# Edge scores as two-row matmuls in four strips, with outer products moved to ScalarE and written-out orders, in an attention and state-space kernel on 8 cores

## The edit

- The score tiles L and R have 98 used rows: query and key row of type k stand in rows 32k and 32k+1. One tensor of rows of both kinds comes from one product; both tiles are made from it by ScalarE with a scale and a bias for each row (VectorE made the right one before, against an indicator loaded from memory).
- The scores of type k are one matmul of 2 rows x 128 columns in its own PSUM bank. The masks are four matmuls of 128 columns. The maximum over types is one instruction over four banks.
- Outer products: ScalarE makes those of units 4-7 and 9-15 (before 11-15), VectorE 0 and 8 (before 0, 2, 8, 9, 10), GpSimd 1, 2, 3 (before 1, 3, 4, 5, 6, 7).
- The cap of the norm of batch 1 goes into its input weights, and no second scaled triangle is made. Two casts of batch 1 go to ScalarE. The last weighting is halved between GpSimd and VectorE, and a weighting waits for two scans where it waited for four.
- The waits ahead of the weight folds, the banks of the row products and of the convolution, and the orders of all four engines change; the orders are written out as lists.

```diff
-KROW = 64
+KROW = 4
+QUAD = 32
+RROWS = QUAD * (TYPES - 1) + 2
-ACT_UNITS = 11
+ACT_FIRST = (4, 9)
-        bank = [ctx.enter_context(nc.psum_tensor(f"bank{i}", [P, 512], F32)) for i in range(8)]
+        scored = ctx.enter_context(nc.psum_tensor("scored", [P, TYPES, 512], F32))
+        bank = [scored[:, i, :] for i in range(TYPES)] + [ctx.enter_context(nc.psum_tensor(f"bank{i}", [P, 512], F32))[:] for i in range(TYPES, 8)]
@@ masks into the banks, and scores (TensorE)
-                for half in range(2):
-                    mm(bank[S_BANK[half]][:, S_COLS[b]], ident_bf[:], NM[:, b, half].rearrange("p k j -> p (k j)"), True, False)
+                for k in range(TYPES):
+                    mm(bank[k][:, S_COLS[b]], ident_bf[:], NM[:, b, k, :], True, False)
             def scores(n):
-                b = n % B
-                if n in folds:
-                    folds[n](1)
                 pe.wait_ge(s["l_ready"], n + 1)
-                for half in range(2):
-                    pe.wait_ge(s["r_ready"], 2 * n + half + 1)
-                    mm(bank[S_BANK[half]][:, S_COLS[b]], L[:, b, :], r_half(R, b, half), False, True).then_inc(s["s_product"], 1)
+                pe.wait_ge(s["r_ready"], n + 1)
+                for k in range(TYPES):
+                    own = slice(QUAD * k, QUAD * k + 2)
+                    x = mm(bank[k][:, S_COLS[n % B]], L[own, n % B, :], R[own, n % B, :], False, True)
+                x.then_inc(s["s_product"], 1)
@@ maximum over types (VectorE); its right_rows is gone
-            def edge_half(n, half):
-                v.wait_ge(s["s_product"], 2 * n + half + 1)
-                nc.vector.tensor_reduce(ES[:, n, half * HALF:(half + 1) * HALF],
-                                        bank[S_BANK[half]][:, S_COLS[n % B]].rearrange("p (k j) -> p j k", k=TYPES), AX.X, ALU.max
+            def edges(n):
+                v.wait_ge(s["s_product"], n + 1)
+                nc.vector.tensor_reduce(ES[:, n, :], scored[:, :, S_COLS[n % B]].rearrange("p k j -> p j k"), AX.X, ALU.max
                                         ).then_inc(s["es_ready"], 1)
@@ tiles (ScalarE)
             def left_rows(n):
                 act.wait_ge(s["rows_product"], n + 1)
-                a_(L[0:TYPES, n % B, :], bank[R_BANK[n % B]][0:TYPES, 0:S], ACT.Identity, bias=row_bias[0:TYPES, n:n + 1]).then_inc(s["l_ready"], 1)
+                a_(L[0:RROWS, n % B, :], bank[C_BANK[n % B]][0:RROWS, ROW], ACT.Identity, bias=left_bias[0:RROWS, n:n + 1],
+                   scale=left_scale[0:RROWS, 0:1]).then_inc(s["l_ready"], 1)
+            def right_rows(n):
+                act.wait_ge(s["rows_product"], n + 1)
+                a_(R[0:RROWS, n % B, :], bank[C_BANK[n % B]][0:RROWS, ROW], ACT.Identity, bias=right_bias[0:RROWS, n:n + 1],
+                   scale=right_scale[0:RROWS, 0:1]).then_inc(s["r_ready"], 1)
@@ start of ScalarE's list
-            act.wait_ge(s["ind_zeroed"], 1)
-            act.dma_start(RI[KROW:LROWS, B, :], ind[KROW:LROWS]).then_inc(s["ind_loaded"], 16)
-            for b in range(B):
-                act.dma_start(RI[0:TYPES, b, :], ind[0:TYPES]).then_inc(s["ind_loaded"], 16)
@@ outer products
         def e_engine(u):
-            if u >= ACT_UNITS:
+            if ACT_FIRST[u // UPB] <= u:
                 return "act"
-            return "dve" if u in (0, 2, 8, 9, 10) else "pool"
+            return "dve" if u in (0, 8) else "pool"
+            def outer_states(b, a):
+                ...
+                for n in (a, a + 1):
+                    o = E[:, ACT_FIRST[b]:(b + 1) * UPB, :].rearrange("p u (g n c) -> p (u g) n c", n=NST, c=CG)[:, :, n, :]
+                    a_(o, XN[:, b, (ACT_FIRST[b] - b * UPB) * GU * CG:].rearrange("p (g c) -> p g c", c=CG), ACT.Copy, scale=BT[:, b, n:n + 1]
+                       ).then_inc(s["e_act_ready"], 1)
@@ ScalarE's list in the scan stage, an excerpt
+            outer_states(0, 8)
+            upper(0)
+            turned(1)
+            keep_rows(0)
+            outer_states(0, 10)
+            ...
+            outer_states(0, 14)
+            upper(2)
+            keep_weights(0)
+            upper(3)
+            first_part(1)
+            outer_states(1, 0)
+            outer_states(1, 2)
+            upper(4)
+            outer_states(1, 4)
+            outer_states(1, 6)
+            upper(5)
```

More of the change, by code:

```diff
@@ L436, in context @@
                 mm(bank[C_BANK[n % B]][:, 0:S], U[:, n, :], PT[:, n, :], False, True).then_inc(s["context_product"], 1)
[L438 to L452, removed]
             def condition(b):
-                mm(bank[CONV_BANK[b]][:, 0:DI], steps, TE[:, b, :], True, False)
+                pe.wait_ge(s["te_ready"], 1)
+                pe.wait_ge(s["u_ready"], SLOTS - B + b + 1)
+                mm(conv(b), steps, TE[:, b, :], True, False)
             def convolve(b):
+                if b == 0:
+                    pe.wait_ge(s["win4_ready"], TAPS)
+                    pe.wait_ge(s["x1_padded"], 1)
                 pe.wait_ge(s["x1_ready"], b + 1)
                 for k in range(TAPS):
-                    x = mm(bank[CONV_BANK[b]][:, 0:DI], X1[:, b, k:k + S], WIN4[:, k, :], False, k == TAPS - 1)
+                    x = mm(conv(b), X1[:, b, k:k + S], WIN4[:, k, :], False, k == TAPS - 1)
                 x.then_inc(s["conv_product"], 1)
@@ L572, in project_out @@
                     x.then_inc(s["out_product"], 1)
[L575 to L578, removed]
+            third_part(0)
+            first_rows(0)
+            second_rows(0)
+            third_rows(0)
+            first_rows(1)
+            third_part(1)
+            edge_masks(0)
+            value_tokens(0, 0)
+            scores(0)
+            second_rows(1)
+            third_rows(1)
@@ new lines, in _ @@
+            value_tokens(1, 0)
+            value_tokens(0, 1)
+            value_tokens(0, 2)
+            value_tokens(1, 1)
+            edge_masks(1)
+            value_tokens(1, 2)
+            scores(1)
+            values(0)
+            turn(0)
+            kept_context(1)
+            kept_context(0)
+            values(1)
+            context(0)
+            edge_masks(2)
+            first_rows(2)
+            third_part(2)
+            second_rows(2)
+            turn(1)
+            third_rows(2)
@@ new lines, in _ @@
+            context(1)
+            value_tokens(2, 0)
+            value_tokens(2, 1)
+            value_tokens(2, 2)
+            third_part(3)
+            scores(2)
+            first_rows(3)
+            second_rows(3)
+            third_rows(3)
+            step_fold(0)
+            value_tokens(3, 0)
+            values(2)
+            step_fold(1)
+            edge_masks(3)
+            final_fold(0)
+            scores(3)
+            final_fold(1)
+            turn(2)
+            value_tokens(3, 1)
@@ new lines, in _ @@
+            value_tokens(3, 2)
+            kept_context(2)
+            context(2)
+            values(3)
+            first_rows(4)
+            third_part(4)
+            second_rows(4)
+            edge_masks(4)
+            turn(3)
+            third_rows(4)
+            kept_context(3)
+            context(3)
+            value_tokens(4, 0)
+            value_tokens(4, 1)
+            scores(4)
+            first_rows(5)
+            value_tokens(4, 2)
+            third_part(5)
+            gain(0)
@@ new lines, in _ @@
+            second_rows(5)
+            gain(1)
+            edge_masks(5)
+            values(4)
+            third_rows(5)
+            value_tokens(5, 0)
+            value_tokens(5, 1)
+            value_tokens(5, 2)
+            kept_context(4)
+            turn(4)
+            scores(5)
+            offsets(0)
+            context(4)
+            values(5)
+            third_part(6)
+            first_rows(6)
+            offsets(1)
+            second_rows(6)
+            third_rows(6)
+            value_tokens(6, 0)
@@ new lines, in _ @@
+            edge_masks(6)
+            value_tokens(6, 1)
+            kept_context(5)
+            scores(6)
+            turn(5)
+            context(5)
+            value_tokens(6, 2)
+            kept_context(6)
+            third_part(7)
+            values(6)
+            first_rows(7)
+            second_rows(7)
+            third_rows(7)
+            value_tokens(7, 0)
+            turn(6)
+            value_tokens(7, 1)
+            edge_masks(7)
+            context(6)
+            scores(7)
@@ L579, in _ @@
             condition(0)
[L580 to L583, removed]
             convolve(0)
[L585 to L588, removed]
+            value_tokens(7, 2)
             turn_convolved(0)
-            context(SLOTS - 1)
+            values(7)
             gate(0)
             project(0)
+            kept_context(7)
+            turn(7)
@@ L593, in _ @@
+            stay_warm(WARM[4], 1)
+            turn_decay(0)
+            context(7)
+            condition(1)
+            turn_products(0)
             convolve(1)
```

(360 more changed lines are left out.)

430 lines of the change are left out of this document (213 added, 217 removed).

## The program it belongs to

```python
q_base = elu(lin(q_encoding, w_qin, b_qin))
for t in range(4):
    cmd = lin(q_base, w_qt[t], b_qt[t]);  xc = x_ctx * mask
    x_joint = concat([x_loc, xc, lin(x_loc, w_pl) * lin(xc, w_pc)])
    q = lin(x_joint, w_q, b_q)
    k = lin(x_joint, w_k, b_k) * lin(cmd, w_pk, b_pk)
    v = lin(x_joint, w_v, b_v) * lin(cmd, w_pv, b_pv)
    for i in 1..4:                       # edge types
        s = (q @ w1[i])[:, :, None] + (k @ w2[i])[:, None, :]
        edge_score += where(adj == i, s, 0)
    e = leaky_relu(edge_score, 0.2);  logits = where(adj > 0, e, -9e15)
    x_ctx = lin(concat([xc, softmax(logits) @ v]), w_mu, b_mu)
x = x + lin(concat([x_loc, x_ctx]), w_cb, b_cb)

xr, gate = split(x @ W_in.T);  xc = silu(causal_conv(xr + t_emb));  xn = layernorm(xc)
Bm, Cm, dt = split(xn @ W_xproj.T);  dt = tanh(dt @ W_dt.T + b_dt) * 0.01
Ad = 1 + dt * A;  Bd = Bm * min(norm(xn), 1)
h = clip(h * Ad + Bd * xn, -10, 10)      # scan over 128 tokens, 16 states x 256 channels
x = x + (Cm . h + D * xn) * silu(gate) @ W_out.T
```

## The kernel as it stood

| | |
|---|---|
| Time, median of 3 runs | 100.03 us (99.45 to 100.33) |
| Profiled execution, slowest core (core 4): span | 98.9 us (its own time: 100.73 us) |
| Spans of the eight cores | 95.1 to 98.9 us |
| Mean granted TensorE clock, core 4 | 0.982 |
| PE busy (matmuls) | 89.5 us (90%) |
| PE weight loads | 68.7 us (69%) |
| DVE (VectorE) busy | 72.6 us (73%) |
| ACT (ScalarE) busy | 38.1 us (39%) |
| POOL (GpSimd) busy | 42.6 us (43%) |
| Chain that ended last | PE 60%, DVE 25%, issue 6%, ACTq 6% |

### Its profile

The page is one execution under the profiler, slowest core; times in us unless marked ns, Lnnn a source line. Parts: engine busy times, 40 slices in busy tenths (PEclk is TensorE's granted clock), DMA queues, the critical chain, the costliest instruction groups (busy, mean ns, idle before and its releaser), DMA issues.

```text
span 98.9 us, 1908 instructions; the slowest of 8 cores (95.1 to 98.9 us)
## 1 busy us (share of the span) xinstructions
PE 89.5 (90%) x669; PEld 68.7 (69%) x669; DVE 72.6 (73%) x230; ACT 38.1 (39%) x108; POOL 42.6 (43%) x70
## 2 busy tenths in 40 slices
PE   6996999999998999999999898997959779999960
PEld 2434488788887899888788667886837468787730
DVE  5013314787787898878667799789999999559971
ACT  1400004443534434353424663453239776234100
POOL 7300100000095000000003239999999999659920
PEclk9999579999999999999999999999999999999999
DMA  2899984000000000000000000000000000000001
GB/s 40 143 254 256 306 265 184 7 0 0 3 0 0 3 0 7 0 0 0 0 0 0 7 0 0 0 3 0 0 0 10 0 0 0 0 7 0 0 0 53
DMA packets 1683, 3.83 MB, mean 39 GB/s; under 512 B 221, under 2 KB 1006, under 8 KB 1674
## 3 DMA queue, kind: packets, MB, share of 16 engines
q1 hardware_dynamic: 1152, 3.28, 12.0%
q10 hardware_dynamic: 522, 0.44, 1.7%
HBM read 3.58 MB, written 0.13 MB: 38 GB/s over the span
## 4 chain that ended last, share of the span: by engine, by line
PE 60%; DVE 25%; issue 6%; ACTq 6%; ACT 1%; DVEq 0%
PE bank L277 58%; DVE V L917 14%; DVE ES L703 2%; ACTq L993 2%; PE bank L411 1%; ACTq L994 1%; DVE E L250 1%; DVE XN L632 1%; DVE WXG L629 1%; ACTq L995 1%; DVE HI L256 1%; DVE inv L835 1%; DVE TRI L629 1%; DVE adec L629 1%; ACT HI L982 1%
## 5 line engine op out<-in xcount | busy, mean ns | idle before, releaser
L917 DVE TENSOR_TENSOR_SCAN V<-bank,HI 128x128 f32<-128x128 f32 x64 | 22.1, 399 | 2.6 <-PE bank L277 2.5
L256 POOL TENSOR_TENSOR HI<-V,CR 128x256 f32<-128x256 f32 x30 | 21.9, 761 | 2.0 <-DVE V L917 2.0
L277 PE MATMUL bank<-TRI,E 128*128 128x128 f32 x128 | 17.6, 281 | 1.2 <-DVE E L250 1.2
L277 PEld LDWEIGHTS bank<-TRI,E 128*128 128x128 f32 x128 | 15.9, 191 | 3.5 <-issue 1.8
L982 ACT ACTIVATE HI<-bank 128x512 f32<-128x512 f32 x16 | 9.5, 595 | 14.5 <-PE bank L277 14.5
L277 PE MATMUL bank<-idle 128*128 128x512 bf16 x29 | 11.1, 541 | 1.0 <-DVE idle L634 1.0
L1159 POOL TENSOR_SCALAR root_of<-mv 128x1 f32<-128x1 f32 x2 | 0.5, 256 | 22.5 <-DVE mv L793 22.4
L277 PE MATMUL bank<-Y,BITS 128*128 128x512 bf16 x32 | 9.9, 380 | 0.3 <-ACT HI L982 0.3
L277 PE MATMUL bank<-XC,W 128*128 128x128 f32 x44 | 9.1, 288 | 0.0
L277 PE MATMUL bank<-RI,L 68*128 68x256 f32 x32 | 8.8, 397 | 0.1
L703 DVE TENSOR_REDUCE ES<-bank 128x64 f32<-128x256 f32 x16 | 6.8, 425 | 2.6 <-PE bank L277 2.4
(11 more groups left out here) (162 smaller groups left out, 172.6 us busy)
## 6 DMA issues: line engine op xcount, KB each, us to landing
ROWS<-rows SPq DMA_DIRECT2D x1, 912.0 KB, 13.7
W<-w SPq DMA_DIRECT2D x1, 608.0 KB, 11.6
W<-w SPq DMA_DIRECT2D x1, 576.0 KB, 8.5
W<-w SPq DMA_DIRECT2D x1, 512.0 KB, 12.4
W<-w SPq DMA_DIRECT2D x1, 384.0 KB, 6.0
ADJ<-adj ACTq DMA_DIRECT2D x1, 128.0 KB, 6.2
XT<-xT ACTq DMA_DIRECT2D x1, 128.0 KB, 10.0
outT<-OUT SPq DMA_DIRECT2D x2, 64.0 KB, 1.5
```

Source lines behind the costliest of these rows:

```text
L256: return e.tensor_tensor(HI[:, u, own].rearrange("p (g t) -> p g t", g=groups), V[:, u % NV, own].rearrange("p (g t) -> p g t", g=groups), ...
L277: return nc.tensor.matmul(o, a, b, start=start, stop=stop, **k)
L917: x = nc.vector.tensor_tensor_scan(V[:, u % NV, gs], bank[u % NBANKS][:, gs], HI[:, u, gs], 0.0, ALU.max, ALU.min)
```

## On the chip

Change in run time: -4.3%.

The changed kernel takes 95.39 us (median of 4 runs, 95.07 to 95.75), the kernel before beside it 99.74 us. The ratio is 0.957 (95% interval 0.948 to 0.965): 4.35 us faster. The profiled execution took 95.75 us; its slowest core, core 0, spans 94.0 us, with a granted clock of 0.964.

A forecast was written before the change was run, and what follows sets the result against it. TensorE was taken to bound the attention stage, GpSimd and VectorE the scans. From 100.0 us, 4 (attention), 2.5 (scans) and 0.5 (start and end) were subtracted to give 93.0 us, range 89.5 to 97.0.

The forecast's parts named there:

- TensorE sets the pace of the attention stage: Attention stage: TensorE is busy 6.97 of the 7 us from 38 to 45 us, one slot every 4.17 us.
- the strips work side by side: Edge scores of a slot: eight two-row passes in 32-row strips cost about 0.3 us instead of 0.93, saving some 0.6.
- 4 of 5 us would come through in the attention stage: Attention stage: shorter scores save 5 us in eight slots, of which 4 us are counted.
- the loop behind the scores comes close to TensorE's shorter slot: Attention slot: the loop of rows, tiles, scores, maximum, exponential, turn, context nearly limits it, so 4 of 5 us count.
- the scan stage gains 2.5 us: Scan stage: GpSimd and VectorE are full, ScalarE is not; three outer products less on each full engine give 2.5 us.
- an earlier exponential at the start and the finer end give 0.5 us: Start and end: no indicator rows loaded, so ScalarE reaches the question's exponential sooner; end split finer; 0.5 us together.
- The strongest way to the other side: Strips don't overlap, passes cost 0.9 us, ScalarE's added work delays scores and scans: 102 us; slower by over 1%: 0.08.

## Afterwards

### Why the prediction was right in its direction, and which terms were off

The forecast was 93.0 us from 100.0, faster; measured were 95.4 us against 99.7, a gain of 4.35 us where 7.0 were summed up. The main cause: the two-row matmuls of the four strips overlap on TensorE, which sets the pace of the attention stage. With the four score matmuls over all 98 rows, which start one by one, the changed kernel takes 99.0 us, about as long as the kernel before beside it (99.8). The second cause is the outer products taken off GpSimd and VectorE: with them shared out as before the changed kernel takes 98.7 us, and 2.8 us more on cores whose clock stays full. The gains don't add, because the written-out orders are the condition for the first: with the attention stage alone in the old order the changed kernel takes 103.2 us, slower than the kernel before, and 101.2 us with the weight folds better placed. In the attention stage neither part gains alone. It takes 31.7 us before, 32.4 with the new order but no overlap, 34.1 with the overlap but the old order, and 29.5 with both.

Point by point:

- That TensorE sets the pace of the attention stage: right. It was busy 23.52 of 24 us before and is 22.90 of 24 after.
- That the strips work side by side, at about 37 ns a pass as in the final collection, 0.3 us a slot instead of 0.93: right in kind, mis-sized. Eight passes hold TensorE for 0.43 us, 54 ns each; full-row passes of the same columns take 1.00 us. Four passes start together, but the second four follow only 0.21 us later and the next matmul 0.20 us behind those, where passes over all rows follow one another after 0.11. The Trainium skill, in TensorEngine Tiling (Array Packing), Theoretical Speedup, gives up to four times for a dimension of at most 32. The trace has 1.00 / 0.43 = 2.3 times.
- That 4 of 5 us would come through in the attention stage: the largest miss. The stage fell from 31.68 to 29.46 us, by 2.2. The scores save 0.50 us a slot, 3.5 us over the seven slots between the first maximum and the last; TensorE's waits grew from 0.4 us to 1.3, and the remaining 0.4 us isn't traced to one cause.
- That the loop behind the scores comes close to TensorE's shorter slot: right, and it weighs more than was allowed for. ScalarE now makes both tiles one after the other (0.46 and 0.45 us), and the rows wait for the context. In the old order this makes the stage 34.07 us, 2.4 more than the kernel before, with TensorE busy for only 20.4 of 24 us. There the scores wait for the second tile seven times, 1.7 us in all, and the rows for the context six times, 1.6 us. The new order fills those gaps with value products, masks and folds of other slots. The forecast gave the orders no term; they are worth 4.6 us in this stage, with the rows in the banks that they now have.
- That the scan stage gains 2.5 us, since GpSimd and VectorE are full: right for the outer products, and luck in the sum. The scans fell from 32.16 to 28.01 us, and the way to the first scan grew by 1.49, a net gain of 2.7. Putting the outer products back costs 2.8 us on cores of full clock, close to the term. But the new orders give about 2 us more in the scans, and the way to the first scan takes most of that back; neither stood in the forecast, and they happen to cancel. The next limit was not named: TensorE, at 27.71 of 28.00 us.
- That an earlier exponential at the start and the finer end give 0.5 us: wrong. The exponential does start sooner behind the sum that it needs (0.27 us behind its start, against 0.53), and the end gives 0.2. But behind the last of the small sums on the question 0.5 to 1.0 us more pass until the first maximum. Two more bias products, a larger copy and two bias instructions now stand ahead of the first rows, and two tiles are made in turn; their shares were not taken apart.
- The strongest way to the other side was that strips don't overlap, with 102 us. It didn't come; brought about on purpose, with the scores over all 98 rows, the time is 99.0 us, so that its price was too high. What could have turned the sign was the order, which the forecast didn't price.

Why the way to the first scan grew isn't isolated by a run, but the traces narrow it down. Up to the input weights of batch 0 the changed kernel is ahead (6.94 us behind the last maximum, against 7.71); from there to the first scan it needs 6.18 us, against 3.92. In that stretch VectorE now normalizes batch 1 and adds up its projection ahead of the first scan: 2.1 us with two short waits, in which one instruction runs three times as long as its twin (below). And TensorE begins the second matmul of the first unit 0.9 us behind ScalarE's copy for it, as the next unit and a projection stand ahead of it in the list, where it followed at once before. ScalarE's outer products are not the reason: with these shared out as before, VectorE reaches the end of batch 1's statistics at the same time (9.95 and 9.96 us behind the last maximum). A list without those two was not tried.

By medians the kernel with the outer products shared out as before takes 98.7 us and the changed one 95.4, a difference of 3.3 us; the stages explain 2.8.

### What to carry to other kernels

Where TensorE sets the pace and a matmul contracts over a few rows only, put the operands on separate 32-row strips and the results in separate banks; for a group as short as this one (two rounds of four passes) count on half the time rather than a quarter. Before counting a saving on the fullest engine, look at how long the loop behind it is and what fills its gaps: shortening the fullest engine turns into waits unless its list is reordered, and a changed kernel in the old order can be slower than the one before. After moving work off the fullest engine, name the one that is next.

### What the runs showed of the hardware

- Strips of rows and strips of columns don't gain alike here. In the four row strips four two-row passes start within 0.02 us, the next four 0.21 us later (eight in 0.43 us, 54 ns each). In the four column strips of the collection such rounds of four follow after 0.11 us (core 4 of the kernel before, from 75.98 us); with the ends of its short groups it is 37 ns a pass (128 in 4.7 us). Passes over 98 or 128 rows, one by one, follow after 0.11 to 0.125 us. The Trainium skill, TensorEngine Tiling (Array Packing), Key Properties, says that a change of tiling mode drains TensorE. The trace has 0.09 us more on either side of the strips than beside passes over 98 rows: 0.205 us from the matmul ahead of them to the first, against 0.112 in three of the slots, and 0.20 us from the last to the next matmul, against 0.11. No run here shows how much of it is that drain.
- A normalization of VectorE from two operands in SBUF took 0.39 us with GpSimd idle and 1.28 us while GpSimd made two outer products. These are VectorE's two instructions, then GpSimd's, in the changed kernel on core 2:

```profile
51.23 0.39 DVE L809 SCALAR_TENSOR_TENSOR XN<-CEN,root_y,ROWS 128x256 f32<-128x256 f32 x1
...
57.15 1.28 DVE L809 SCALAR_TENSOR_TENSOR XN<-CEN,root_y,ROWS 128x256 f32<-128x256 f32 x1 [0.46 <-POOL root_y L1520]
```
```profile
57.09 2.27 POOL L260 TENSOR_TENSOR E<-XN,BT 128x512 f32<-128x512 f32 x2
```

  The Trainium skill, SBUF — State Buffer, Who interferes with whom, says that a VectorE instruction with two SBUF inputs contends with a GpSimd instruction that reads SBUF. The trace agrees: VectorE's instruction ends at 58.43 us, behind the first of the two outer products, which ends at about 58.2 us (estimated as half of the 2.27 us). So an outer product taken off GpSimd may also shorten VectorE's list; how much of the gain here is that was not measured.
- In the profiled executions three of eight cores had a mean granted clock below 0.99 before, four in the changed kernel, and seven with the old attention order. Core 0 of the changed kernel ran at 1.2 GHz (0.50) from 14 to 20 us, behind a microsecond in which TensorE was busy for 0.55 us. Core 2 was busy for 0.49 us of the same microsecond and kept 2.4 GHz, so the same program keeps or loses it. The four cores that lost it span 93.7 us by their median, the others 91.0. Waits in the middle of the kernel can cost more than their own time: with the old attention order six cores lost the clock a second time, and their attention stage took at least 1.1 us longer than on the core that kept it (36.06 against 34.96).
